# Four projections taken from fp32 to split high and low halves in a tokenizer, attention and channel-mix kernel

## The chip, the cores and the metric

The kernel runs on all 8 cores of one Trainium2 chip. Each core takes 8 of the 64 images, as four pairs, and needs nothing from the others. The metric is the device time of the slowest core in microseconds, the median of several runs.

## The reference, cut to what matters

```python
# x (64, 3, 224, 224): 196 patches of 768 pixels for each image, D = 256
h = einsum('npd,ed->npe', patches, W) + b + pos
n = layernorm(h)
scores = where(causal, einsum('bsd,de,bte->bst', n, qk, n) / 16, -inf)
h = h + einsum('bst,btd,de->bse', softmax(scores), n, ov)
n = layernorm(h)                                  # n_prev: one token earlier, 0 at the first
xr = mu_r * n + (1 - mu_r) * n_prev
xk = mu_k * n + (1 - mu_k) * n_prev
h = h + sigmoid(xr @ W_r) * (square(relu(xk @ W_k)) @ W_v)
```

## The kernel before, in words

A pair of images is one tile of 392 columns (2 x 196 tokens) over 128 partitions, in two halves of the 256 features (c = 0, 1). For each pair a (0 to 3) the work is: the patch product E, from three groups of pixels; turning h into token rows (T) for the statistics; the projection Q with the centred qk; scores S, exponentials, turned and weighted sums Z; the projection O with ov; `second_h`, which adds h and gives h2T; turning it (Y) for the second norm's statistics; then the feed-forward part. In this part `x2_scale` multiplies h2T by a row of 1/std, `x2_shift` adds a row of -mean/std, `previous_r` and `previous_k` write (1 - mu) times the token before, `mix_r` and `mix_k` add mu times x2, the projections R and K follow, `tanh` (which gives the sigmoid), `relu` and `square`, the projection V (`project_kv`), `gating` and `result`, and two stores.

TensorE (PE) takes two kinds of product. `project` (L701) multiplies plain fp32 tiles: Q, R, K and V use it, two matmuls of 392 columns for each output half; the trace has two instructions for each of them. `three_pass` (L695) multiplies tiles that were split into a high part, rounded to the format fp32r, and a low part, the rest: high x high, high x low, low x high. The patch product of pairs 1 to 3 and O use it. A split costs one `copy` (L255) and one `subtract` (L261) for each tile.

Every engine has its order written out by hand, pair by pair, in its block (SyncE, which issues all DMAs; GpSimd, called POOL; ScalarE, ACT; VectorE, DVE; PE). The table `ENGINES` says which of DVE (v), ACT (a) and POOL (g) does each instance of an elementwise step, and `BANKS` gives each product its PSUM bank. Waits are on semaphores that a step raises when done.

The row of 1/std and -mean/std travels so: DVE makes the variance, POOL raises it to the power -1/2 (L493) and multiplies by the negative mean (L495), PE turns the result to a line (`line_of_y`), ACT or DVE copies it from PSUM, SyncE stores it to HBM and reads it back on 128 partitions (`row_y`). Pair 3 takes the row straight from PE instead. In the feed-forward part xr, xk and kk have two buffers each, and `gate` has one for each pair.

Of the kernel before, what the change touches and what calls it, by code (L numbers as in the profile page):

```python
# [21 lines left out]
F32R = mybir.dt.float32r  # L22
# [40 lines left out]
}  # L63
WARM_BANK = 0
TURNED_X, TURNED_Y = (0,), (3,)
CARRIED_X = (1, 2, 3)
CARRIED_Y = (0, 1, 2)
HRING = 1
# [3 lines left out]
    "wp_high": "aavavv", "wp_low": "ggvgvv", "pat_high": "aavaaavav", "pat_low": "vvvgggggg", "embed_T": "vavvvavv",  # L72
    "ht_done": "aavavvaa", "q_done": "aavavaav", "p_normal": "vvavaavaaavaavva", "pt_done": "aaaaaaaavvvvaaaa",
    "z_high": "aaaaaaaa", "x2_scaled": "vvvggvvv", "x2_done": "gvvvvvvv", "prev_r": "vavaaava", "prev_k": "aavaaaaa",
    "relu_done": "vaavavva", "kk_done": "avavaaaa", "result_done": "ggvvvggv", "ov_high": "a", "ov_low": "g",
    "x_row_copied": "a", "x_line_copied": "vva", "y_line_copied": "vaa",
# [31 lines left out]
def block_kernel(nc, x, Wp, qk, ov, Wr, Wk, Wv, columns, out):  # L108
    with ExitStack() as ctx:
# [21 lines left out]
        row_mean = sb("row_mean", [128, DC])  # L131
        Wp_w = sb("Wp", [128, PC, D])
# [68 lines left out]
        stored = [sem(f"stored{c}") for c in range(DC)]  # L201
# [42 lines left out]


# [38 lines left out]
        def high_part(eng, a, c, pairs, full, tile, made, product, done):  # L284

            eng.wait_ge(*made.done(a, c))
            if a - HRING in pairs:
                eng.wait_ge(*product.done(a - HRING, DC - 1))
            copy(eng, tile[a % HRING][:, c, :], full[a % 2][:, c, :]).then_inc(done.sem(a, c), 1)

        def low_part(eng, a, c, full, tile, made, done):

            eng.wait_ge(*made.done(a, c))
            o = full[a % 2][:, c, :]
            subtract(eng, o.bitcast(F32R), o, tile[a % HRING][:, c, :]).then_inc(done.sem(a, c), 1)
# [126 lines left out]
        def square(eng, a, c):  # L422
            o = kk[a % 2][:, c, :]
# [4 lines left out]
        def result(eng, a, c):  # L428
            o = gate[a][:, c, :]
# [4 lines left out]
        def _(sp):  # L434
# [10 lines left out]
            def weight(n):  # L445
                sp.dma_start(whole[n][:], (qk, ov, Wr, Wk, Wv)[n]).then_inc(w_came[n], 16)
# [503 lines left out]
```

## Time and profile before

| what | value |
|---|---|
| time, median of 3 runs | 126.26 us (126.07 to 127.82) |
| time of the profiled execution | 126.17 us |
| its span on the slowest core (2) | 124.2 us |
| spans of the 8 cores | 122.0 to 124.2 us |
| granted TensorE clock, 8 cores | 0.996 to 1.000 |
| HBM read, written | 8.58 MB, 1.62 MB |

The span runs from the first to the last instruction of a core. The execution's own time is 2.0 us longer. A busy time is the sum of what an engine's instructions cover; matmuls overlap, so what one costs in a row of them is the distance of their starts and not its duration. VectorE's instructions overlap a little too.

### The profile page before, as it was taken

To read this page: it belongs to the slowest core of one execution; us is meant where nothing else is said; L and a number is where in the kernel's file an instruction comes from. 1 tells how busy PE (TensorE), PEld (TensorE's weight loads), DVE (VectorE), ACT (ScalarE), POOL (GpSimd) and SP (SyncE) were. 2 spreads that over 40 slices of the span, in tenths; PEclk is the share of its full clock that TensorE was granted. 3 is DMA by queue.
4 is the path that set the end of the run, shared out by engine and by line. 5 is a ranking of instruction groups with operands and counts; after the bars stand their busy time and mean duration, and the time that the engine had idled before them with its cause. 6 is when DMAs were issued, how large, how long until landed. Compare 5 with 4: busy or idle time off the path is not lost.

```text
span 124.2 us, 1807 instructions; the slowest of 8 cores (122.0 to 124.2 us)
## 1 busy us (share of the span) xinstructions
PE 116.4 (94%) x582; PEld 89.2 (72%) x582; DVE 82.9 (67%) x236; ACT 47.9 (39%) x120; POOL 34.8 (28%) x44
## 2 busy tenths in 40 slices
PE   4999999999999999999999999989999899799980
PEld 4854659878989969998589998966765465355530
DVE  0022599635269994079875868999999999702952
ACT  4111373561054026075950366352134839330400
POOL 5222001597007871000030300342413734000060
PEclk9999999999999999999999999999999999999999
DMA  4999999940000000300002004001222010100143
GB/s 109 165 257 277 309 310 321 345 140 0 0 0 0 3 5 1 81 21 0 0 5 33 17 14 116 8 0 30 101 83 46 0 65 0 65 5 0 72 183 133
DMA packets 5888, 10.31 MB, mean 83 GB/s; under 512 B 850, under 2 KB 3704, under 8 KB 5880
## 3 DMA queue, kind: packets, MB, share of 16 engines
q1 hardware_dynamic: 5880, 10.21, 28.0%
q8 instruction: 5, 0.08, 0.3%
q14 instruction: 3, 0.02, 0.1%
HBM read 8.58 MB, written 1.62 MB: 82 GB/s over the span
## 4 chain that ended last, share of the span: by engine, by line
PE 44%; DVE 27%; DMA 13%; ACT 5%; issue 5%; SPq 3%; POOL 1%; DVEq 0%
PE bank L705 16%; DMA Wp<-in_tok_W 5%; PE bank L697 4%; PE bank L698 4%; PE bank L699 4%; DMA row_y<-stored_line_y 4%; PE bank L814 4%; PE bank L793 3%; DMA row_x<-stored_line_x 3%; PE bank L721 3%; DVE xk L647 3%; ACT P L527 3%; DVE x L396 3%; PE bank L746 2%; DVE xr L647 2%
## 5 line engine op out<-in xcount | busy, mean ns | idle before, releaser
L527 ACT ACTIVATE P<-P,neg_max 98x98 f32<-98x98 f32 (+1 forms) x16 | 6.5, 410 | 23.4 <-DVE neg_max L629 23.4
L705 PE MATMUL bank<-xr,Wr 128*128 128x392 f32 x32 | 11.7, 497 | 0.7 <-DVE xr L647 0.7
L705 PE MATMUL bank<-hT,qk 128*128 128x392 f32 x32 | 11.7, 498 | 0.0
L705 PE MATMUL bank<-xk,Wk 128*128 128x392 f32 x32 | 11.4, 495 | 0.3 <-DVE xk L647 0.3
L705 PE MATMUL bank<-kk,Wv 128*128 128x392 f32 x32 | 10.9, 493 | 0.0
L793 PE MATMUL bank<-hT,q 128*98 128x98 f32 (+1 forms) x64 | 10.0, 295 | 0.0
L814 PE MATMUL bank<-PT,ht 98*128 98x196 f32 (+1 forms) x64 | 10.0, 304 | 0.0
L814 PEld LDWEIGHTS bank<-PT,ht 98*128 98x128 f32 x64 | 9.4, 191 | 0.3 <-issue 0.2
L659 DVE SCALAR_TENSOR_TENSOR gate<-gate,bank 128x392 f32<-128x392 f32 x8 | 4.5, 558 | 7.6 <-PE bank L705 7.6
L746 PE MATMUL bank<-pix,Wp 128*128 128x392 f32 x24 | 9.3, 537 | 0.1
L705 PEld LDWEIGHTS bank<-xk,Wk 128*128 128x128 f32 x32 | 6.0, 190 | 4.7 <-issue 0.6
L431 POOL TENSOR_TENSOR gate<-gate,h2T 128x392 f32<-128x392 f32 x4 | 4.4, 1094 | 17.1 <-DVE gate L659 17.1
L705 PEld LDWEIGHTS bank<-xr,Wr 128*128 128x128 f32 x32 | 5.8, 190 | 4.7 <-DVE xr L647 1.3
L705 PEld LDWEIGHTS bank<-kk,Wv 128*128 128x128 f32 x32 | 6.0, 190 | 4.3
L488 POOL TENSOR_TENSOR rstd<-var_epsX,minus_half 98x4 f32<-98x4 f32 x4 | 4.1, 1014 | 17.2 <-DVE var_epsX L604 17.2
L622 DVE CUSTOM_DVE_ANT_0 P<-bank,row_x,rstd 98x98 f32<-98x98 f32 (+1 forms) x16 | 5.4, 368 | 4.9 <-DMA row_x<-stored_line_x 4.3
L793 PEld LDWEIGHTS bank<-hT,q 128*98 128x98 f32 x64 | 8.4, 166 | 0.1
L255 DVE CAST WpH<-Wp 128x256 fp32r<-128x256 f32 x3 | 1.1, 359 | 10.8 <-DMA Wp<-in_tok_W 10.8
L493 POOL TENSOR_TENSOR rstd_shift<-var_epsY,minus_half 98x4 f32<-98x4 f32 x4 | 4.8, 1192 | 12.3 <-DVE var_epsY L604 12.3
L705 PEld LDWEIGHTS bank<-hT,qk 128*128 128x128 f32 x32 | 5.7, 190 | 3.3 <-DVE qk L579 0.4
L746 PEld LDWEIGHTS bank<-pix,Wp 128*128 128x128 f32 x24 | 4.8, 213 | 4.2 <-DMA Wp<-in_tok_W 1.3
L315 DVE TENSOR_SCALAR hT<-bank,cols 128x392 f32<-128x392 f32 x6 | 3.7, 621 | 4.5 <-PE bank L699 3.9
(137 smaller groups left out, 271.4 us busy)
## 6 DMA issues: line engine op xcount, KB each, us to landing
pix<-in_x SPq DMA_DIRECT2D x9, 392.0 KB, 7.4
out<-gate SPq DMA_DIRECT2D x8, 196.0 KB, 1.9
pix<-in_x SPq DMA_DIRECT2D x6, 196.0 KB, 5.1
row_y<-stored_line_y SPq DMA_DIRECT2D x3, 392.0 KB, 4.7
Wp<-in_tok_W SPq DMA_DIRECT2D x6, 128.0 KB, 5.3
row_x<-stored_line_x SPq DMA_DIRECT2D x3, 150.1 KB
qk<-in_attn_qk SPq DMA_DIRECT2D x1, 256.0 KB, 6.0
ov<-in_attn_ov SPq DMA_DIRECT2D x1, 256.0 KB, 7.8
```

The costliest lines, as they stand in the source:

```text
L493: pool.tensor_tensor(inverse, var_eps["Y"][a][:], minus_half[:], ALU.pow).then_inc(rstd_y.sem(a), 1)
L527: act.activation(P[a % 2][:, i, b], P[a % 2][:, i, b], ACT.Exp, bias=neg_max[a][:, i, h:h + 1], scale=1.0, accum_out=row_sum[a][:, i, h:h ...
L622: dve.tensor_tensor_reduce(P[a % 2][:, i, b], bank("S", a, i)[0:TT, b], row_x[a % 2][:, i * T:i * T + (h + 1) * TT], rstd[a][:, n:n + 1], ...
L647: dve.scalar_tensor_tensor(o, tokens(a, c), mu[:, c:c + 1], o, ALU.mult, ALU.add).then_inc(done.sem(a), 1)
L659: dve.scalar_tensor_tensor(o, o, 1.0, bank("V", a, c)[:, 0:PAIR], ALU.add, ALU.mult).then_inc(gated.sem(a), 1)
L697: pe.matmul(o, lh, rh, start=first, stop=False)
L698: pe.matmul(o, lh, rl, start=False, stop=False)
L699: return pe.matmul(o, ll, rh, start=False, stop=last)
L705: mm = pe.matmul(o[:, 0:PAIR], weight[:, c, e], data[:, c, :], start=c == 0, stop=c == DC - 1)
L746: mm = pe.matmul(bank("E", 0, m)[:, 0:PAIR], Wp_w[:, n, m * 128:(m + 1) * 128], pix[n // 2][:, n % 2, :], start=n == 0, stop=n == PC - 1)
L793: pe.matmul(bank("S", a, i)[0:TT, query_block(h)], q[a % 2][:, c, qs], hT[a][:, c, ks], start=c == 0, stop=False)
L814: mm = pe.matmul(bank("Z", a, m)[:, i * T + k * TT:(i + 1) * T], ht[a][:, 2 * i + k, e], PT[a % 2][:, i, key_block(k)], start=k == 0, stop ...
```

## The change

- Q, R, K and V are made by `project_split`, six fp32r matmuls for an output half. For that the weights are split once (`weight_high_part`, `weight_low_part`; numbers 0, 2, 3, 4 are qk, Wr, Wk, Wv), and h, xr, xk and kk are split for every pair and half (`hidden_high`, `hidden_low`, `r_high_part` and so on): 32 high and 32 low parts of 392 columns.
- The column means of qk and ov come from one matmul on the sum of the two 128-row chunks (`chunk_sum`), instead of two matmuls.
- The second norm's shift is made on VectorE (`shift_of_y`), no longer on POOL.
- Wr, Wk and Wv are loaded into the storage of the patch weights, once these have been used and split.
- xr, xk, kk have one buffer and their split halves one; `gate` has two for four pairs, so `tanh` of pairs 2 and 3 waits until the result of pair 0 and 1 has been stored.
- All hand-written orders, the bank table and the engine table are new.

```diff
-    "relu_done": "vaavavva", "kk_done": "avavaaaa", "result_done": "ggvvvggv", "ov_high": "a", "ov_low": "g",
+    "relu_done": "aaaaavaa", "kk_done": "aaaaavaa", "result_done": "ggggggvv", "ov_high": "a", "ov_low": "v", "added": "vg",
...
+HT_RING, Q_RING, GATE_RING = 4, 2, 2
+FULL_RING = {"xr": 1, "xk": 1, "kk": 1}
...
-        whole = [sb(name, [128, DC, D]) for name in ("qk", "ov", "Wr", "Wk", "Wv")]
+        whole = [sb(name, [128, DC, D]) for name in ("qk", "ov")] + [Wp_w[:, 2 * g:2 * g + 2, :] for g in range(PG)]
+        high = {n: sb(f"w{n}H", [128, DC, D], F32R) for n in WEIGHTS_SPLIT}
+        low = {n: sb(f"w{n}L", [128, DC, D], F32R) for n in WEIGHTS_SPLIT}
+        hH, hL = split("h", [128, DC, PAIR])
+        xr_s = split("xr", [128, DC, PAIR])
+        xk_s = split("xk", [128, DC, PAIR])
+        kk_s = split("kk", [128, DC, PAIR])
...
+        def chunk_sum(eng, n):
+            eng.wait_ge(w_came[n], 16)
+            eng.tensor_tensor(chunks_added[:, n, :], whole[n][:, 0, :], whole[n][:, 1, :], ALU.add).then_inc(added.sem(0, n), 1)
...
+        def hidden_high(eng, a, c):
+            eng.wait_ge(*embed_T.done(a, c))
+            if a - 1 in WEIGHTS_SPLIT[0]:
+                eng.wait_ge(*q_made.done(a - 1, DC - 1))
+            copy(eng, hH[:, c, :], hT[a][:, c, :]).then_inc(h_high.sem(a, c), 1)
+
+        def hidden_low(eng, a, c):
+            eng.wait_ge(*h_high.done(a, c))
+            subtract(eng, hL[:, c, :], hT[a][:, c, :], hH[:, c, :]).then_inc(h_low.sem(a, c), 1)
+
+        def high_part(eng, a, c, full, parts, made, product, done):
             eng.wait_ge(*made.done(a, c))
+            if a >= 1:
+                eng.wait_ge(*product.done(a - 1, DC - 1))
+            copy(eng, parts[0][:, c, :], full[a % len(full)][:, c, :]).then_inc(done.sem(a, c), 1)
+
+        def low_part(eng, a, c, full, parts, made, done):
             eng.wait_ge(*made.done(a, c))
+            subtract(eng, parts[1][:, c, :], full[a % len(full)][:, c, :], parts[0][:, c, :]).then_inc(done.sem(a, c), 1)
...
+            if a >= len(o):
+                eng.wait_ge(*freed.done(a - len(o), c if len(o) == 1 else DC - 1))
+            scaled_copy(eng, by_image(o[a % len(o)][:, c, :]), x2[a % 2][:, c, :, 0:T], factor[:, c:c + 1]).then_inc(done.sem(a, c), 1)
...
-                pool.wait_ge(*rstd_y.done(a, 0))
-                pool.tensor_tensor(shift, neg_mean[a][:], inverse, ALU.mult).then_inc(shift_y.sem(a), 1)
...
+                if a >= GATE_RING:
+                    act.wait_ge(stored[a % 2][c], 16 * ((a - GATE_RING) // 2 + 1))
+                act.activation(gate[a % GATE_RING][:, c, :], bank("R", a, c)[:, 0:PAIR], ACT.Tanh, scale=0.5).then_inc(tanhed.sem(a), 1)
...
-                for c in range(DC):
-                    mm = pe.matmul(bank("M", 0, n)[:, 0:D], average[:], whole[n][:, c, :], start=c == 0, stop=c == DC - 1)
+                pe.matmul(bank("M", 0, n)[:, 0:D], average[:], chunks_added[:, n, :], start=True, stop=True).then_inc(means, 1)
...
                 pe.wait_ge(*mixed_k.done(a, DC - 1))
-                project(bank("K", a, m), m, Wk_w, xk[a % 2]).then_inc(k_made.sem(a), 1)
+                if a == 0:
+                    pe.wait_ge(*w_low.done(0, 3))
+                wait(pe, *k_low.parts(a, 0, 1))
+                project_split(bank("K", a, m), m, (high[3], low[3]), xk_s).then_inc(k_made.sem(a), 1)
```

How the orders move shows at two places. The first is POOL, before: its part from the second norm of pair 0 on (`x20` and `x21` are the two x2 buffers, `rstd_shift` the pair of rows to be turned, `gate0` the gate of pair 0).

```order
L493 TENSOR_TENSOR rstd_shift0<-var_epsY0,minus_half 98x4
L495 TENSOR_TENSOR rstd_shift0<-neg_mean0,rstd_shift0 98x4
L396 TENSOR_TENSOR x20<-x20,row_y0 128x2x196
L493 TENSOR_TENSOR rstd_shift1<-var_epsY1,minus_half 98x4
L495 TENSOR_TENSOR rstd_shift1<-neg_mean1,rstd_shift1 98x4
L493 TENSOR_TENSOR rstd_shift2<-var_epsY2,minus_half 98x4
L495 TENSOR_TENSOR rstd_shift2<-neg_mean2,rstd_shift2 98x4
L387 TENSOR_TENSOR x21<-h2T1,row_y1 128x2x196
L387 TENSOR_TENSOR x20<-h2T2,row_y0 128x2x196
```

POOL after the change, from the first x2 multiplication of pair 0 on (`xkL`, `xrL`, `kkL` are low parts, L278 is `subtract`):

```order
L455 TENSOR_TENSOR x20<-h2T0,row_y0 128x2x196
L464 TENSOR_TENSOR x20<-x20,row_y0 128x2x196
L278 TENSOR_TENSOR xkL<-xk0,xkH 128x392
L278 TENSOR_TENSOR xrL<-xr0,xrH 128x392
L278 TENSOR_TENSOR xkL<-xk0,xkH 128x392
L455 TENSOR_TENSOR x21<-h2T1,row_y1 128x2x196
L570 TENSOR_TENSOR rstd_shift2<-var_epsY2,minus_half 98x4
L464 TENSOR_TENSOR x21<-x21,row_y1 128x2x196
L278 TENSOR_TENSOR xrL<-xr0,xrH 128x392
L278 TENSOR_TENSOR xkL<-xk0,xkH 128x392
L278 TENSOR_TENSOR xrL<-xr0,xrH 128x392
```

Between the first x2 multiplication and the last low part that V of pair 3 needs, POOL has 20 wide instructions now (4 of x2, 13 low parts, 3 results), and had 5 (3 of x2, 2 results).

The second place is VectorE around the shift of pair 1's x2 and the statistics of pair 3, after the change (L739 is the mix, L676 the statistics, L272 `copy`):

```order
L739 SCALAR_TENSOR_TENSOR xk0<-x21,cols,xk0 128x392
L733 TENSOR_TENSOR h2T3<-bank2,hT3 128x392
L272 COPY line_y0<-bank6 8x98
L278 TENSOR_TENSOR kkL<-kk0,kkH 128x392
L739 SCALAR_TENSOR_TENSOR xk0<-x21,cols,xk0 128x392
L676 BN_STATS statY3<-bank4 98x6
L739 SCALAR_TENSOR_TENSOR xr0<-x21,cols,xr0 128x392
L676 BN_STATS statY3<-bank4 98x6
L278 TENSOR_TENSOR xkL<-xk0,xkH 128x392
L676 BN_STATS statY3<-bank5 98x6
```

And before, VectorE from the first x2 multiplication on (L387 scales, L396 shifts, L594 to L604 are the variance):

```order
L387 TENSOR_TENSOR x20<-h2T0,row_y0 128x2x196 x2
L588 BN_STATS statY1<-bank1 98x6 x2
L396 TENSOR_TENSOR x20<-x20,row_y0 128x2x196
L594 TENSOR_TENSOR mean_gap<-statY1 98x4
L595 SCALAR_TENSOR_TENSOR m2_eps<-statY1 98x4
L597 SCALAR_TENSOR_TENSOR minus_mean_twice<-statY1 98x4
L599 SCALAR_TENSOR_TENSOR mean_gap<-mean_gap 98x4
L602 TENSOR_SCALAR neg_mean1<-minus_mean_twice 98x4
L604 SCALAR_TENSOR_TENSOR var_epsY1<-m2_eps,mean_gap 98x4
```

Low parts of kk, xk and xr now stand between the mixes, most of them with both inputs in SBUF. From the first x2 multiplication to the last low part of kk, VectorE has 16 mixes, 8 scalings and shifts with rows in SBUF, 11 low parts and 1 square: 36 wide instructions with both inputs in SBUF. It also has 4 scalings and shifts with rows in PSUM, 4 of ZL, 4 of h2T, 5 gatings, 8 statistics, 6 high parts, 2 previous-token products, 1 relu and some small ones.

## Rows read from the trace of the kernel before

**Rows 1.** The page, busy time, share of the span and instructions by engine.
```profile
PE 116.4 (94%) x582; PEld 89.2 (72%) x582; DVE 82.9 (67%) x236; ACT 47.9 (39%) x120; POOL 34.8 (28%) x44
```

**Rows 2.** Windows: busy time of each engine, PEclk, DMA share, GB/s.
```profile
14.00:24.00 10.00, 9.71 (x49) 7.80 (x48) 8.86 (x21) 5.40 (x9) 1.40 (x2) 1.00 0.99 327
44.00:54.00 10.00, 10.00 (x67) 8.88 (x66) 5.00 (x24) 3.27 (x12) 2.21 (x3) 1.00 0.15 34
77.90:108.10 30.20, 28.56 (x121) 19.20 (x120) 29.89 (x74) 14.04 (x29) 11.25 (x11) 1.00 0.14 41
```

**Rows 3.** Timeline of PE: start, duration, instructions.
```profile
19.37 0.34 PE L698 MATMUL bank<-pat0L,WpH 128*128 128x392 f32 x1
...
23.30 0.34 PE L699 MATMUL bank<-pat1H,WpL 128*128 128x392 f32 x1
...
91.80 2.80 PE L705 MATMUL bank<-xr,Wr 128*128 128x392 f32 x8
94.44 1.48 PE L705 MATMUL bank<-xk,Wk 128*128 128x392 f32 x4
...
112.55 8.06 PE L705 MATMUL bank<-kk,Wv 128*128 128x392 f32 x24
```

**Rows 4.** The chain that ended last, two pieces: start, duration, what.
```profile
14.48 0.88 PE bank L739 x4
...
107.18 13.45 PE bank L705 x40
```

**Rows 5.** Timeline of the first row of the second norm, to the first x2.
```profile
70.98 0.25 DVE L255 COPY line_y<-bank 8x98 f32<-8x98 f32 x1
...
72.45 0.35 SPq L466 DMA_DIRECT2D row_y<-stored_line_y  x1
...
77.91 1.04 DVE L387 TENSOR_TENSOR x<-h2T,row_y 128x392 f32<-128x392 f32 x2 [0.20 <-issue]
```

**Rows 6.** Timeline of VectorE and POOL, places where both run.
```profile
38.10 1.87 POOL L261 TENSOR_TENSOR pat0L<-pix,pat0H 128x784 fp32r<-128x784 f32 x1 [7.70 <-DVE pat0H L255]
38.13 1.86 DVE L599 SCALAR_TENSOR_TENSOR mean_gap<-mean_gap 98x4 f32<-98x4 f32 x1
39.92 1.87 POOL L261 TENSOR_TENSOR pat1L<-pix,pat1H 128x784 fp32r<-128x784 f32 x1
40.02 1.78 DVE L604 SCALAR_TENSOR_TENSOR var_epsX<-m_eps,mean_gap 98x4 f32<-98x4 f32 x1
...
99.53 1.01 POOL L431 TENSOR_TENSOR gate<-gate,h2T 128x392 f32<-128x392 f32 x1
99.90 1.60 DVE L647 SCALAR_TENSOR_TENSOR xk<-x,cols,xk 128x392 f32<-128x392 f32 x2
104.13 1.92 DVE L647 SCALAR_TENSOR_TENSOR xk<-x,cols,xk 128x392 f32<-128x392 f32 x2
104.28 1.34 POOL L431 TENSOR_TENSOR gate<-gate,h2T 128x392 f32<-128x392 f32 x1 [3.74 <-DVE gate L659]
```

**Rows 7.** Timeline of VectorE and POOL, the same kinds with the other idle.
```profile
84.42 1.02 DVE L261 TENSOR_TENSOR ZL<-bank,ZH 128x392 fp32r<-128x392 f32 x2
93.93 1.16 DVE L647 SCALAR_TENSOR_TENSOR xr<-x,cols,xr 128x392 f32<-128x392 f32 x2
83.09 1.42 DVE L588 BATCH_NORM_STATS2 statY<-bank 98x6 f32<-98x256 f32 x4
92.40 0.42 DVE L258 TENSOR_SCALAR xr<-x,rest 128x392 f32<-128x392 f32 x1
118.72 1.01 POOL L431 TENSOR_TENSOR gate<-gate,h2T 128x392 f32<-128x392 f32 x1 [13.11 <-DVE gate L659]
```

**Rows 8.** Timeline and DMA issues of the end: last gating, result, store.
```profile
120.72 0.56 DVE L659 SCALAR_TENSOR_TENSOR gate<-gate,bank 128x392 f32<-128x392 f32 x1 [0.75 <-PE bank L705]
121.31 0.57 DVE L431 TENSOR_TENSOR gate<-gate,h2T 128x392 f32<-128x392 f32 x1
...
out<-gate SPq DMA_DIRECT2D x8, 196.0 KB, 1.9
```

More of the change, by code:

```diff
@@ L282, in ov_low_part, with weight_high_part, weight_low_part @@
             subtract(eng, ov_s[1][:], ov_w[:], ov_s[0][:]).then_inc(ov_low.sem(0), 1)
-        def high_part(eng, a, c, pairs, full, tile, made, product, done):
+        def weight_high_part(eng, n):
+            if n == 0:
+                eng.wait_ge(centred[0], DC)
+            elif n == 4:
+                eng.wait_ge(halved, 1)
+            else:
+                eng.wait_ge(w_came[n], 16)
+            copy(eng, high[n][:], whole[n][:]).then_inc(w_high.sem(0, n), 1)
+        def weight_low_part(eng, n):
+            first = WEIGHTS_SPLIT[n][0]
+            if first > 0:
+                eng.wait_ge(*{0: q_made, 2: r_made, 3: k_made, 4: kv_made}[n].done(first - 1, DC - 1))
+            eng.wait_ge(*w_high.done(0, n))
+            subtract(eng, low[n][:], whole[n][:], high[n][:]).then_inc(w_low.sem(0, n), 1)
@@ L445, in weight @@
             def weight(n):
+                if n >= 2:
+                    for m in range(DC):
+                        sp.wait_ge(*embedded[m].done(0, n - 2))
+                    wait(sp, *wp_low.parts(0, 2 * (n - 2), 2 * (n - 2) + 1))
                 sp.dma_start(whole[n][:], (qk, ov, Wr, Wk, Wv)[n]).then_inc(w_came[n], 16)
@@ new lines, in _ @@
+            r_high_part(act, 0, 0); z_high_part(act, 3, 0); z_high_part(act, 3, 1); k_high_part(act, 0, 1); relu(act, 0, 0)
+            square(act, 0, 0); previous_k(act, 1, 0); relu(act, 0, 1); kk_high_part(act, 0, 0); k_high_part(act, 1, 0)
+            previous_k(act, 1, 1); previous_r(act, 1, 0); previous_r(act, 1, 1); k_high_part(act, 1, 1); square(act, 0, 1)
+            tanh(0, 0); kk_high_part(act, 0, 1); tanh(0, 1); r_high_part(act, 1, 1); relu(act, 1, 0); square(act, 1, 0)
+            relu(act, 1, 1); square(act, 1, 1); kk_high_part(act, 1, 0); previous_r(act, 2, 0); tanh(1, 0)
@@ new lines, in _ @@
+            previous_k(act, 2, 1); previous_r(act, 2, 1); k_high_part(act, 2, 0); tanh(1, 1); r_high_part(act, 2, 0)
+            k_high_part(act, 2, 1); r_high_part(act, 2, 1); previous_r(act, 3, 0); previous_k(act, 3, 0)
+            previous_k(act, 3, 1); relu(act, 2, 0); previous_r(act, 3, 1); square(act, 2, 0); kk_high_part(act, 2, 0)
+            r_high_part(act, 3, 0); kk_high_part(act, 2, 1); tanh(2, 0); r_high_part(act, 3, 1); relu(act, 3, 0)
+            square(act, 3, 0); relu(act, 3, 1); square(act, 3, 1); kk_high_part(act, 3, 1); tanh(2, 1); tanh(3, 0); tanh(3, 1)
@@ L693, in _ @@
+            square(dve, 2, 1); mix_r(3, 1); gating(0, 1); kk_low_part(dve, 2, 1); gating(1, 0); gating(1, 1)
+            r_low_part(dve, 3, 0); r_low_part(dve, 3, 1); gating(2, 0); kk_high_part(dve, 3, 0); kk_low_part(dve, 3, 0)
+            kk_low_part(dve, 3, 1); gating(2, 1); gating(3, 0); result(dve, 3, 0); gating(3, 1); result(dve, 3, 1)
         @block.tensor
@@ L782, in project_q @@
                 wait(pe, *embed_T.parts(a, 0, 1))
+                if a in WEIGHTS_SPLIT[0]:
+                    pe.wait_ge(*w_low.done(0, 0))
+                    wait(pe, *h_low.parts(a, 0, 1))
+                    project_split(bank("Q", a, m), m, (high[0], low[0]), (hH, hL)).then_inc(q_made.sem(a), 1)
+                    return
                 project(bank("Q", a, m), m, qk_w, hT[a]).then_inc(q_made.sem(a), 1)
@@ L845, in project_r @@
                 pe.wait_ge(*mixed_r.done(a, DC - 1))
-                project(bank("R", a, m), m, Wr_w, xr[a % 2]).then_inc(r_made.sem(a), 1)
+                if a == 0:
+                    pe.wait_ge(*w_low.done(0, 2))
+                wait(pe, *r_low.parts(a, 0, 1))
+                project_split(bank("R", a, m), m, (high[2], low[2]), xr_s).then_inc(r_made.sem(a), 1)
             def project_k(a, m, *free):
@@ L859, in project_kv @@
                 wait(pe, *kk_done.parts(a, 0, 1))
-                project(bank("V", a, m), m, Wv_w, kk[a % 2]).then_inc(kv_made.sem(a), 1)
+                if a == 0:
+                    pe.wait_ge(*w_low.done(0, 4))
+                wait(pe, *kk_low.parts(a, 0, 1))
+                project_split(bank("V", a, m), m, (high[4], low[4]), kk_s).then_inc(kv_made.sem(a), 1)
             pe.wait_ge(ident_made, 1)
```

265 lines of the change are left out of this document (143 added, 122 removed), and 28 rows, old and new, of the table BANKS.

## Prediction, made before the changed kernel was timed

> **What bounds the kernel now.** I read the page's busy times first [rows 1]: PE is busy 116.4 of 124.2 us, VectorE 82.9, ScalarE 47.9, POOL 34.8. As shares of the whole span they say that PE is the bound and that three engines have room. Then I read the windows [rows 2], since the change puts its work into one stage. At 44 to 54 us PE is full and VectorE half idle. From 77.9 to 108.1 us, the feed-forward part, VectorE is busy 29.89 of 30.20 us, and PE 28.56. Both are full there. Last came the chain of waits: its last long piece is 13.45 us of PE alone from 107.18 us on, 40 fp32 instructions [rows 4]. So PE bounds the first 75 us and the last 14; in between it is held up by VectorE as much as by itself. A shorter product pays in full in the first and last stretch, and in the middle only if its operands come as fast.
>
> **What PE gains.** Two output halves of an fp32 projection go from 91.80 to 94.44 us, eight instructions, so 1.32 us for one half [rows 3]. In the patch product, 22 starts from 19.37 to 23.30 us are 0.179 us apart, so six passes take 1.07 us. The saving is 0.25 us for a half; with 4 projections, 4 pairs and 2 halves, 32 x 0.25 = 8.0 us. The column means took 0.88 us for one weight [rows 4] and take half: two weights save 0.9 us. PE loses 8.9 us in all, and adds no waits in the first stage that its own work does not cover, but for one: ScalarE now makes both halves of h and both high parts of pair 0 in turn, where VectorE and ScalarE shared two instructions. I take 0.8 us for that (about one and a half instructions of ScalarE), between 0 and 2.
>
> **When the feed-forward part starts.** Its first x2 needs the first row of the second norm: the copied line stands at 70.98 us, the load is issued at 72.45, the first x2 starts at 77.91 [rows 5]. On PE the line of pair 0 comes after less work now: 8 halves of Q at 0.25 and the means, 2.9 us, and 0.8 us less for what was moved past it (scores and turning of pairs 3 and 2 behind it, O of pair 1 ahead of it). So 77.9 - 3.7 + 0.8 = 75.0 us. The other engines have room until then: VectorE gets about 8 us more by the same counts, and half of 44 to 54 us was idle. The shift moved to VectorE costs a small instruction, hidden in the same way. The weights that wait for the patch weights' storage are issued behind pixels into a DMA queue that is 0.99 full from 14 to 24 us [rows 2] and are used at 80 us, so I cost them at nothing.
>
> **What the operands cost.** VectorE alone, from the first x2 to the last low part of kk: 16 mixes at 0.58 (two take 1.16 [rows 7]) are 9.3 us; 37 others of 392 columns at 0.51 (two take 1.02) are 18.9; 8 statistics at 0.35 are 2.8; 8 high parts and previous-token products at 0.34 are 2.7; small ones and the rest 2.3. Together 36.0 us. The same stretch of the kernel before is the 30.2 us of [rows 2], to the last square. That is 6 us more, against a start 2.9 us sooner. Were this all, VectorE would end at 111.0.
>
> But POOL takes part now. The trace shows what two such engines do to each other [rows 6]. A variance step of 4 columns takes 1.86 us instead of about 0.16 and ends with POOL's 1.87 us low part that began 0.03 us before it; the next, 1.78 us, ends with POOL's next. Two mixes take 1.60 and 1.92 us beside a POOL result, and 1.16 without one; and POOL's result takes 1.34 us at 104.28, where it waits for a mix, and 1.01 alone [rows 7]. Instructions of VectorE that read one input from PSUM show nothing of the kind. So a VectorE instruction with both inputs in SBUF and a wide POOL instruction exclude each other, for the whole of the one that came first. Their times add. VectorE has 36 of them in the stretch: 16 x 0.58 + 20 x 0.51 = 19.5 us, and two variance chains and shifts, 1.2 us. POOL has 20 wide ones at 1.01, 20.2 us. The sum is 40.9 us, and longer than VectorE's own 36.0: this pair of engines, and neither alone, is the bound.
>
> The 40.9 us hold only if the resource is never idle, which means that all of VectorE's other work, 36.0 - 20.7 = 15.3 us, lies beside POOL's. From below the loss is nothing, from above all 15.3 us. POOL has 20.2 us to lie beside, so it is nearer the lower end; but both engines take their work in a fixed order, and wait for ScalarE's high parts and for single buffers of xr, xk and kk. I take a third, 5.1 us.
>
> The Trainium skill bears on this in "SBUF — State Buffer", section "Who interferes with whom". By it the lock takes in copies, casts and tensor_scalar of fp32 from SBUF to SBUF as well, since those use both ports. No row here shows such a pair wide against wide. By that rule the 8 high parts and previous-token products of VectorE would join the sum, 8 x 0.34 = 2.7 us, an estimate, and the time would be 131.3 us.
>
> **The end.** After the last low part of kk, PE makes two halves of V, 2.1 us, then gating 0.56, result 0.57 and the store: from 121.88 us to the span's end at 124.2 are 2.3 us [rows 8]. Together 5.6 us. Before, 112.55 to 120.6 us was V of three pairs in a row; now only V of pair 3 is behind the last operand.
>
> **The sum.** 75.0 + 40.9 + 5.1 + 5.6 = 126.6 us of span, and 2.0 us around it as in the profiled execution (126.17 against 124.2): 128.6 us. The profiled execution lies 0.1 us below the median of 126.26, so no correction. The bounds of the same sum: without any exclusion 75.0 + 36.0 + 5.6 + 2.0 = 118.6; with none of VectorE's other work covered 138.8.
>
> **Rivals.**
>
> *PE decides, and the kernel is faster.* If VectorE and POOL interleave with little loss, or if the exclusion is weaker than the rows suggest, PE's 8.9 us come out in full: 126.17 - 8.9 = 117.3, and VectorE's own work says 118.6. A little friction gives 117 to 122. For it: PE is 94% busy, and the exclusion is seen in only some five places of the kernel before, with short queues. Against it: in each of them the victim ended with the other engine's instruction.
>
> *The single buffers and the gate decide, and the kernel is slower still.* Tanh of pair 2 waits for the store of pair 0, tanh of pair 3 for the store of pair 1. POOL makes these results, behind its low parts. A late result costs 1.01 on POOL, 1.9 us of store [rows 8], then tanh, gating, result: each of two steps in a row adds about 4 us if POOL is the late one. ScalarE is in order, so relu and square of pair 3 stand behind the waiting tanh of pair 2. It decides from the point at which POOL's result of pair 0 ends after about 112 us. Price 3 to 7 us on top: 132 to 136. For it: I lay the first result at 108 to 110 us, near that point.
>
> *Half of it.* PE's gain and the engines' loss meet between 122 and 126 us, no change.
>
> *TensorE's clock.* It is granted 1.00 in all windows with PE over 90% busy. PE will be about 65% busy in the feed-forward part. If it falls to the lower of its two levels, 1.2 GHz, the last product of two halves takes 4.3 instead of 2.1 us and others come later by as much: 133 to 138. Nothing in the trace shows it.
>
> **How the numbers follow.** The forecast, exclusion decides, 0.42, with its own range 125 to 133. PE decides 0.25. Gate and buffers 0.20. Half of it 0.08. Clock 0.05. A difference under 2% (123.7 to 128.8 us) is about what a measurement of this kernel can't tell from no change. Faster by over 2%: 0.25. Within: 0.08 and half of the forecast, together 0.29. Slower: the other half of the forecast, the gate and the clock, 0.46. The range that leaves out a tenth on each side is 119.0 to 136.0.
>
> **What would show it.** Right: mixes and low parts on VectorE of 1.0 us and more beside POOL instructions from 75 to 118 us; VectorE over 95% busy there by the trace, POOL over 50%; PE under 75% busy, with its waits on low parts; first x2 near 75 us; six passes still 1.07 us. Wrong: PE over 90% busy after 80 us; or the last low part of kk before 113 us; or ScalarE idle in front of tanh with a store as the releaser for more than 3 us, which would be the second rival; or the first x2 later than 78 us, which would mean that the loss began earlier than I say.

## The result: 2.4% slower, and the profile after

The changed kernel takes 129.82 us (median of 4 runs, 129.42 to 129.98), against 126.26 us for the kernel before on the same chip (three runs, 126.07 to 127.82). The ratio of the means is 1.024, with a 95% interval of 1.014 to 1.034: slower, though whether by more than 2% these runs don't say. Except for experiments 3 and 11, times and ratios in this text are of executions in the fast state; in the slow one the cores of a die show a lower granted clock and the time is longer, as in a fourth run of the kernel before (140.93 us). The forecast was 128.6 us, slower. The profiled execution took 129.42 us, with a span of 127.6.

The page, busy time by engine, as [rows 1]:

```profile
PE 109.1 (86%) x642; PEld 98.4 (77%) x642; DVE 103.7 (81%) x261; ACT 63.1 (49%) x151; POOL 60.5 (47%) x62
```

PE lost 7.3 us of busy time (8.9 us of work were forecast to go), and VectorE gained 20.8. The windows, as [rows 2]; the second row contains the first, and the last two are the feed-forward part, from VectorE's first x2 to its last low part:

```profile
14.00:24.00 10.00, 8.88 (x49) 7.89 (x48) 8.96 (x14) 6.47 (x13) 4.17 (x3) 1.00 1.01 331
14.00:44.00 30.00, 25.92 (x157) 24.03 (x157) 27.59 (x54) 14.82 (x33) 17.42 (x12) 1.00 0.41 136
44.00:54.00 10.00, 10.00 (x67) 9.62 (x66) 9.11 (x32) 4.60 (x13) 2.76 (x2) 1.00 0.10 16
77.86:108.00 30.14, 24.14 (x142) 22.09 (x141) 29.54 (x68) 18.16 (x39) 19.24 (x17) 1.00 0.11 28
108.00:121.40 13.40, 10.77 (x57) 9.53 (x55) 13.15 (x21) 8.56 (x19) 9.65 (x8) 1.00 0.17 63
```

and the kernel before from 14 to 44 us:

```profile
14.00:44.00 30.00, 29.54 (x161) 25.03 (x160) 21.35 (x51) 11.61 (x21) 13.12 (x8) 1.00 0.41 132
```

From 14 to 44 us PE is now idle for 4.1 us, where it was idle for 0.5. From 77.86 us on VectorE is busy 98% of the time, POOL 66%, PE 80%. The chain of waits says the same by engine, on the page of the kernel before and on that of the changed one:

```profile
PE 44%; DVE 27%; DMA 13%; ACT 5%; issue 5%; SPq 3%; POOL 1%; DVEq 0%
...
DVE 45%; PE 31%; issue 7%; DMA 6%; SPq 5%; POOL 2%; ACT 1%; DVEq 0%
```

PE's waits in the feed-forward part (who waited, for whom, us in all, times, longest):

```profile
PE bank L794 <- DVE xkL L278: 3.8, 3, 1.6
PE bank L818 <- DVE h2T L733: 2.2, 2, 1.5
```

Three waits for the low part of xk are the largest of them. What holds VectorE is seen in its timeline (start, duration, line, operation):

```profile
87.95 1.11 DVE L464 TENSOR_TENSOR x<-x,row_y 128x392 f32<-128x392 f32 x1
88.99 1.11 DVE L272 CAST xrH<-xr 128x392 fp32r<-128x392 f32 x1
...
90.63 0.55 DVE L733 TENSOR_TENSOR h2T<-bank,hT 128x392 f32<-128x392 f32 x1
...
91.93 1.39 DVE L739 SCALAR_TENSOR_TENSOR xk<-x,cols,xk 128x392 f32<-128x392 f32 x1
```

and POOL's timeline over the same time:

```profile
87.64 1.02 POOL L570 TENSOR_TENSOR rstd_shift<-var_epsY,minus_half 98x4 f32<-98x4 f32 x1 [1.13 <-DVE var_epsY L692]
88.63 1.25 POOL L464 TENSOR_TENSOR x<-x,row_y 128x392 f32<-128x392 f32 x1
90.18 1.41 POOL L278 TENSOR_TENSOR xrL<-xr,xrH 128x392 fp32r<-128x392 f32 x1 [0.30 <-DVE xrH L272]
91.54 1.36 POOL L278 TENSOR_TENSOR xkL<-xk,xkH 128x392 fp32r<-128x392 f32 x1
```

The cast at 88.99 us, against 0.35 for the same cast at 95.79, ends 0.2 us after POOL's instruction. The mix at 91.93 us, 0.58 alone by [rows 7], takes 1.39. The sum of a PSUM bank and hT at 90.63 us lies wholly beside POOL's low part and takes its usual 0.55. The start of the stage, as [rows 5], in the timeline of POOL and VectorE:

```profile
76.91 1.01 POOL L455 TENSOR_TENSOR x<-h2T,row_y 128x392 f32<-128x392 f32 x1
...
77.86 0.56 DVE L455 TENSOR_TENSOR x<-h2T,row_y 128x392 f32<-128x392 f32 x1
```

and the copy of the first line of the second norm, from which the row of this x2 comes:

```profile
70.92 0.24 DVE L272 COPY line_y<-bank 8x98 f32<-8x98 f32 x1
```

The end, as [rows 8], on VectorE:

```profile
119.63 1.76 DVE L278 TENSOR_TENSOR kkL<-kk,kkH 128x392 fp32r<-128x392 f32 x2
121.31 0.55 DVE L751 SCALAR_TENSOR_TENSOR gate<-gate,bank 128x392 f32<-128x392 f32 x1
122.95 0.56 DVE L751 SCALAR_TENSOR_TENSOR gate<-gate,bank 128x392 f32<-128x392 f32 x1 [1.09 <-PE bank L796]
...
124.62 0.57 DVE L503 TENSOR_TENSOR gate<-gate,h2T 128x392 f32<-128x392 f32 x1
```

Against [rows 5, 8] the feed-forward part starts at nearly the same time as before (77.86 on VectorE, 77.91 before), and the last result is 3.3 us later (124.62 against 121.31). So all of the loss lies behind 77.9 us, and none of what PE saved ahead of it shows as time.

### The profile page after: what moved, and what is told of

Its sections match the earlier page's. It is cut to its first block, busy times and chain, and to the rows that moved or that the text cites. A ratio compares the mean times of both kernels' runs of the same rounds, so it can differ in the third digit from the quotient of the medians.

```text
span 127.6 us, 2071 instructions; the slowest of 8 cores (126.0 to 127.6 us)
## 1 busy us (share of the span) xinstructions
PE 109.1 (86%) x642; PEld 98.4 (77%) x642; DVE 103.7 (81%) x261; ACT 63.1 (49%) x151; POOL 60.5 (47%) x62
## 4 chain that ended last, share of the span: by engine, by line
DVE 45%; PE 31%; issue 7%; DMA 6%; SPq 5%; POOL 2%; ACT 1%; DVEq 0%
PE bank L794 6%; DMA pix<-in_x 6%; PE bank L914 5%; PE bank L795 5%; PE bank L796 5%; PE bank L893 5%; DVE xr L739 4%; DVE x L464 3%; DVE hH L272 3%; DVE xk L739 3%; PE bank L818 3%; DVE pat0L L278 2%; DVE statY L676 2%; DVE statX L672 2%; SPq L550 2%
## 5 line engine op out<-in xcount | busy, mean ns | idle before, releaser
L272 DVE CAST WpH<-Wp 128x256 fp32r<-128x256 f32 x4 | 1.2, 294 | 10.0 <-DMA Wp<-in_tok_W 10.0
L278 POOL TENSOR_TENSOR xkL<-xk,xkH 128x392 fp32r<-128x392 f32 x5 | 6.2, 1234 | 6.1 <-ACT xkH L272 4.8
L503 POOL TENSOR_TENSOR gate<-gate,h2T 128x392 f32<-128x392 f32 x6 | 7.5, 1273 | 3.0 <-DVE gate L751 3.0
L794 PE MATMUL bank<-xkH,w3H 128*128 128x392 f32 x16 | 5.7, 356 | 3.8 <-DVE xkL L278 3.8
L278 POOL TENSOR_TENSOR xrL<-xr,xrH 128x392 fp32r<-128x392 f32 x5 | 6.7, 1340 | 3.9 <-ACT xrH L272 3.6
L794 PE MATMUL bank<-kkH,w4H 128*128 128x392 f32 x16 | 5.7, 357 | 1.5 <-DVE kkL L278 0.9
L278 POOL TENSOR_TENSOR hL<-hT,hH 128x392 fp32r<-128x392 f32 x3 | 3.2, 1065 | 7.6 <-ACT hH L272 7.6
L278 POOL TENSOR_TENSOR WpL<-Wp,WpH 128x256 fp32r<-128x256 f32 x5 | 3.6, 729 | 6.5 <-DVE WpH L272 4.4
L739 DVE SCALAR_TENSOR_TENSOR xk<-x,cols,xk 128x392 f32<-128x392 f32 x8 | 6.6, 848 | 0.1
L818 PE MATMUL bank<-ident,h2T 128*98 128x128 f32 x32 | 4.5, 275 | 2.2 <-DVE h2T L733 2.2
L275 ACT ACTIVATE xk<-x,rest 128x392 f32<-128x392 f32 x7 | 4.2, 614 | 3.9 <-DVE x L464 3.9
```

The source lines that it names most:

```text
L278: return eng.tensor_tensor(o, full, f32(high), ALU.subtract)
L503: eng.tensor_tensor(o, o, h2T[a][:, c, :], ALU.add).then_inc(result_done.sem(a, c), 1)
L739: dve.scalar_tensor_tensor(o, tokens(a, c), mu[:, c:c + 1], o, ALU.mult, ALU.add).then_inc(done.sem(a), 1)
L794: pe.matmul(o, lh, rh, start=first, stop=False)
L818: mm = pe.transpose(o[0:TT, at:at + 128], tile[:, c, t * TT:(t + 1) * TT], ident[:])
```

## Experiments

Twelve measurements, on four chips; each is compared with the kernel before on its own chip, and where no ratio stands none could be formed. The diffs show the changed calls alone.

**1. POOL's low parts of the feed-forward part cut to 4 columns.** The other 388 columns of these 13 low parts are left out, and their tiles cleared at the start.

```diff
-subtract(eng, parts[1][:, c, :], full[a % len(full)][:, c, :], parts[0][:, c, :])
+n = slice(0, 4 if eng is nc.gpsimd else PAIR)
+subtract(eng, parts[1][:, c, n], full[a % len(full)][:, c, n], parts[0][:, c, n])
```

> The changed kernel, with the 13 low parts of xr, xk and kk that POOL makes cut from 392 to 4 columns (the rest of the low tiles is set to zero once at the start, and not computed). Order, waits, VectorE's and TensorE's work stay. Theory A, exclusion: POOL and VectorE exclude each other on instructions that need a second path to SBUF, so removing some 13 us of POOL's time lets VectorE's stretch from the first x2 to the last low part of kk fall from 43.4 us to about 38; time 129.8 - 5 = about 125, and VectorE's mixes come down to 0.6 us each. Theory B, volume: VectorE is slow because it has too much to do; POOL's length does not matter; 129 to 130. Theory C, single buffers: shorter low parts free buffers and operands sooner, worth 1 to 2 us, with the mixes' durations unchanged; 128 to 129.

Measured: 125.4 us (four runs, 124.76 to 125.9), ratio 0.993 (0.987 to 0.999). The timeline of VectorE, with the mix that took 1.39 us in the changed kernel in the middle:

```profile
78.41 0.56 DVE L456 TENSOR_TENSOR x<-h2T,row_y 128x392 f32<-128x392 f32 x1
...
92.11 0.63 DVE L742 SCALAR_TENSOR_TENSOR xk<-x,cols,xk 128x392 f32<-128x392 f32 x1
...
115.71 1.75 DVE L278 TENSOR_TENSOR kkL<-kk,kkH 128x392 fp32r<-128x392 f32 x2
```

The stretch is 39.05 us (78.41 to 117.46) instead of 43.5 (77.86 to 121.39). VectorE has exactly the same instructions in both. The whole stretch in one window, changed kernel and this one:

```profile
77.86:121.40 43.54, 34.91 (x197) 31.62 (x195) 42.69 (x88) 26.73 (x57) 28.89 (x24) 1.00 0.13 39
...
78.41:117.46 39.05, 33.64 (x194) 31.49 (x192) 38.06 (x88) 26.57 (x55) 17.74 (x24) 1.00 0.15 43
```

VectorE's 88 instructions cover 42.69 us in one and 38.06 in the other, while its idle time stays about the same, 0.8 and 1.0 us. So the gain is not from operands or buffers that came sooner: the instructions themselves are shorter. POOL's 13 wide low parts alone cost VectorE 4.5 us, and without them the time is back at that of the kernel before, or 0.7% under it.

**2. The same 13 low parts on VectorE.**

```diff
-"k_low": "gggvgvgv", "r_low": "ggvgggvv", "kk_low": "vvgggvvv"
+"k_low": "vvvvvvvv", "r_low": "vvvvvvvv", "kk_low": "vvvvvvvv"
```

> The changed kernel, with POOL's 13 low parts of xr, xk and kk given to VectorE, each near the place where its high part is ready. Nothing is left out. Theory A, exclusion: VectorE gains 13 x 0.51 = 6.6 us of work and loses the waiting for 13 wide POOL instructions, about 6 us; time 129 to 131. Theory B, volume: VectorE's stretch grows by the 6.6 us in full; 136 to 137. Theory C, single buffers: a low part comes 0.5 us sooner once VectorE reaches it, but its fixed order delays it; 131 to 134.

Measured: 132.97 us, ratio 1.055 (1.049 to 1.062), between the first theory and the second. The stretch is 46.1 us on the slowest core (78.13 to 124.21). But this core's granted clock was lower there than in the changed kernel. The windows of core 0, the slowest, and of core 7:

```profile
78.00:124.00 46.00, 38.74 (x198) 36.05 (x196) 44.51 (x100) 26.62 (x56) 13.48 (x11) 0.89 0.13 36
...
77.39:123.11 45.72, 34.79 (x198) 31.71 (x196) 44.20 (x100) 26.92 (x56) 15.31 (x11) 1.00 0.13 36
```

On core 0 PE waited for VectorE twice for more than 2 us, and behind each wait the clock was 0.50, the lower of its two levels, for some us. The second of these:

```profile
109.61 0.66 PE L794 MATMUL bank<-xkH,w3H 128*128 128x392 f32 x1 [2.61 <-DVE xkL L278]
```

Core 7, at a clock of 1.00, has a stretch of 45.7 us, so the clock is 0.4 us of the 46.1. VectorE took on 13 x 0.51 = 6.6 us, and the stretch grew by 2.6 us on core 0 and 2.2 on core 7. So 4.0 to 4.4 us came back, close to the 4.5 of experiment 1. The exclusion is real, and POOL's help is still worth more than it costs: without it VectorE has too much work by itself.

**3. R, K and V back to plain fp32.** Their splits go, xr, xk and kk have two buffers again; Q in three passes, the chunk sums and the shared storage stay. PE got waits at ten places that keep a PSUM bank from being written too early.

```diff
-project_split(bank("R", a, m), m, (high[2], low[2]), xr_s)
+project(bank("R", a, m), m, Wr_w, xr[a % 2])
```

(and so for K and V)

> The changed kernel with R, K and V back in plain fp32 (no split of xr, xk, kk and of their weights; two buffers each for xr, xk, kk again; ten waits on PE that the low parts had made needless). Q stays in three passes, the chunk sum, the shift on VectorE, the storage and the orders stay. Theory A', VectorE's own work plus 0.34 us of port waiting for each low part of POOL: the stretch from the first x2 to the last operand of V falls from 43.4 to 28 to 32 us, PE takes 6 us more and is the bound again from 85 us on; 123 to 126. If the loss ahead of the feed-forward part decides (the first x2 at 77.9 us instead of 75.0), the time stays above 127.

Measured: 127.51 us (127.3 to 128.4) against 128.01 before on that chip (127.57 to 128.54): no difference that these runs can tell. The expected 123 to 126 us did not come; the other branch, over 127, did. The stretch from its first x2 to the start of VectorE's last square, and this x2:

```profile
77.70:108.70 31.00, 28.77 (x124) 19.71 (x123) 26.62 (x65) 15.21 (x31) 6.92 (x7) 1.00 0.10 33
```

```profile
77.70 0.55 DVE L452 TENSOR_TENSOR x<-h2T,row_y 128x392 f32<-128x392 f32 x1
```

VectorE has room again, and PE is the fuller of the two. The core of this profile had a granted clock of 0.88 from 14 to 44 us. The splits of R, K and V, with the single buffers that came with them, are what makes the kernel slower than before. What Q's passes save ahead of 77.7 us doesn't reach the end here either.

**4. Q back to plain fp32.** R, K and V stay in three passes.

> The changed kernel with Q back in plain fp32 (no split of h and of the centred qk, one more wait on PE). Everything else stays. PE takes 2 us more ahead of the feed-forward part, VectorE loses 6 instructions there, ScalarE 8 and POOL 3. Theory A', the early loss comes from VectorE's casts and low parts that stand behind POOL's patch parts: the idle time of PE from 14 to 44 us (4.1 us) shrinks to about 2, so that Q in three passes bought nothing; 129 to 131, within 1% of the changed kernel. Theory D, Q's product is worth its 2 us: 131 to 132.

Measured: 129.67 us, ratio 1.013 (1.009 to 1.018). The window from 14 to 44 us, and below it VectorE's first x2 in the timeline:

```profile
14.00:44.00 30.00, 29.79 (x156) 26.22 (x155) 24.66 (x51) 14.46 (x32) 16.82 (x10) 0.88 0.42 135
```

```profile
77.63 0.55 DVE L455 TENSOR_TENSOR x<-h2T,row_y 128x392 f32<-128x392 f32 x1
```

With 2 us more work, and at a granted clock of 0.88 besides, PE is full there, and the first x2 comes no later than the 77.86 us with Q in three passes. Q's passes save PE time that it then spends waiting for operands. The changed kernel itself was not run on this chip; its ratio was 1.024 and 1.019 on two others.

**5. One cast of the early part from VectorE to ScalarE.** In the changed kernel VectorE's cast of h stands for 4.05 us behind POOL:

```profile
29.86 4.05 DVE L272 CAST hH<-hT 128x392 fp32r<-128x392 f32 x1
```

POOL's timeline at that time, changed kernel:

```profile
27.54 2.50 POOL L565 TENSOR_TENSOR rstd<-var_epsX,minus_half 98x4 f32<-98x4 f32 x1 [1.26 <-DVE var_epsX L692]
30.01 1.85 POOL L278 TENSOR_TENSOR pat1L<-pix,pat1H 128x784 fp32r<-128x784 f32 x1
31.83 1.87 POOL L278 TENSOR_TENSOR pat0L<-pix,pat0H 128x784 fp32r<-128x784 f32 x1
```

```diff
-hidden_high(dve, 1, 0)
+hidden_high(act, 1, 0)
```

> The changed kernel with one cast moved: the high part of h of pair 1's first half goes from VectorE, where it took 4.05 us behind two wide POOL instructions, to ScalarE. Theory A', the port: PE's wait of 1.45 us for 1/std of pair 1 goes or is halved, the first x2 comes about 1 to 2 us sooner, and since VectorE's stretch behind it keeps its length, the time falls by as much; 128 to 129. If the 4.05 us were not the port but a wait for data, the cast on ScalarE is as late and the time stays at 129.8.

Measured: 130.28 us, ratio 1.017 (1.012 to 1.022); the expected gain did not come, and the first x2 starts at 78.9 us. VectorE's timeline:

```profile
30.59 4.23 DVE L272 CAST w4H<-Wp 128x512 fp32r<-128x512 f32 x1
34.74 2.63 DVE L278 TENSOR_TENSOR hL<-hT,hH 128x392 fp32r<-128x392 f32 x1
```

and POOL's:

```profile
30.87 1.85 POOL L278 TENSOR_TENSOR pat1L<-pix,pat1H 128x784 fp32r<-128x784 f32 x1
32.68 1.86 POOL L278 TENSOR_TENSOR pat0L<-pix,pat0H 128x784 fp32r<-128x784 f32 x1
```

The block passed to the instruction that was next in line, the cast of a weight, and the one after it. It belongs to POOL's row of wide instructions and not to the cast that happened to stand there, nor to a wait of that cast for its data.

**6. Four gate buffers instead of two,** two of them in pixel buffers that are free by then.

```diff
-HT_RING, Q_RING, GATE_RING = 4, 2, 2
+HT_RING, Q_RING, GATE_RING = 4, 2, 4
```

> The changed kernel with four gate buffers instead of two (the third and fourth lie in pixel buffers that are free by then), so that no tanh waits for a store. Theory A': tanh of pairs 2 and 3 waited 1.0 and 0.6 us for stores in the trace, beside VectorE's last low parts, so the gain is under 1 us; 129 to 130. Theory C, gate and single buffers decide: ScalarE's order is freed, 3 us or more; 126 to 127.

Measured: 130.05 us, ratio 1.015 (1.012 to 1.019), against 130.16 and 1.019 (1.013 to 1.025) for experiment 7, on another chip. ScalarE's last instructions, in the timeline of this kernel:

```profile
120.74 0.50 ACT L614 ACTIVATE pix<-bank 128x392 f32<-128x392 f32 x1 [0.69 <-PE bank L796]
121.81 0.50 ACT L614 ACTIVATE pix<-bank 128x392 f32<-128x392 f32 x1 [0.57 <-PE bank L796]
```

and in the changed kernel:

```profile
120.27 0.50 ACT L614 ACTIVATE gate<-bank 128x392 f32<-128x392 f32 x1 [0.96 <-DMA out<-gate]
121.38 0.50 ACT L614 ACTIVATE gate<-bank 128x392 f32<-128x392 f32 x1 [0.61 <-DMA out<-gate]
```

The waits for stores go, and waits for PE's product stand in their place. The gate buffers cost nothing that these runs can tell, and the 3 us or more of the rival did not come.

**7. The changed kernel again, on another chip,** as a base for experiments 8 to 10.

> The changed kernel once more, unchanged, beside the kernels of this call, since the runs of the last call lay on a chip where the kernel before took 128.0 us. All theories: ratio to the kernel before 1.02 to 1.03.

Measured: 130.16 us, ratio 1.019 (1.013 to 1.025).

**8. The kernel before with the chunk sums alone.**

```diff
-pe.matmul(bank("M", 0, n)[:, 0:D], average[:], whole[n][:, c, :], start=c == 0, stop=c == DC - 1)
+pe.matmul(bank("M", 0, n)[:, 0:D], average[:], chunks_added[:, n, :], start=True, stop=True)
```

> The kernel before with one part of the change alone: the column means of qk and ov from one matmul on added chunks (the sums on VectorE and POOL, both idle at that moment). PE loses 0.9 us of work ahead of and beside the centring that Q of pair 0 waits for. If PE is the bound in the first stretch, as the rows of the kernel before say, 0.5 to 0.9 us are saved, ratio 0.993 to 0.996; if VectorE's chain of centring and patch parts is the bound there, nothing, 0.998 to 1.002.

Measured: 128.60 us (nine runs), ratio 1.007 (1.003 to 1.011), slightly slower. PE's timeline, on core 4:

```profile
14.72 0.79 PE L744 MATMUL bank<-chunks_added,average 128*128 128x256 f32 x2 [0.71 <-DVE chunks_added L275]
...
18.09 0.79 PE L744 MATMUL bank<-chunks_added,average 128*128 128x256 f32 x2 [1.53 <-POOL chunks_added L275]
```

and on core 0 of the kernel before (experiment 11), at the same granted clock of 0.81:

```profile
17.59 1.31 PE L739 MATMUL bank<-ov,average 128*128 128x256 f32 x4 [1.34 <-DMA ov<-in_attn_ov]
```

0.45 us of PE's work are saved at each weight, and waits of 0.71 and 1.53 us stand in front. But before the second weight PE already waited 1.34 us, for its load. The first instruction of Q starts at 18.70 us here and at 18.73 there. So these rows show why nothing is gained; where the 0.7% go they don't show.

**9. The kernel before with V of pairs 1 to 3 in three passes,** its split tiles in the storage of patches that are done; V of three pairs stands in a row at the end there [rows 3].

> The kernel before with only V of pairs 1 to 3 in three passes. High parts on ScalarE and low parts on VectorE stand in the last 16 us, where both engines are mostly idle; POOL takes none but the weight's. Split tiles lie in the patch parts' storage, each pair its own. Theory A', three passes pay where the operands' cost lies beside idle engines: PE's last stretch shrinks by 6 x 0.25 = 1.5 us, ratio 0.987 to 0.991. If splitting costs as much wherever it stands: 1.00 or more.

Measured: 127.93 us (ten runs), ratio 1.003 (1.000 to 1.007); the expected gain of about 1% did not come. V of three pairs now takes 6.8 us (113.85 to 120.6, core 5) instead of 8.06. What became of it shows in POOL's timeline, here on core 5:

```profile
120.60 2.33 POOL L452 TENSOR_TENSOR gate<-gate,h2T 128x392 f32<-128x392 f32 x2 [13.37 <-DVE gate L681]
```

and on the same core of the kernel before (experiment 11):

```profile
119.10 1.01 POOL L431 TENSOR_TENSOR gate<-gate,h2T 128x392 f32<-128x392 f32 x1 [13.10 <-DVE gate L659]
120.42 1.01 POOL L431 TENSOR_TENSOR gate<-gate,h2T 128x392 f32<-128x392 f32 x1 [0.30 <-DVE gate L659]
```

The products end faster than POOL makes the results from them: its two results stand back to back and end at 122.93 us, where VectorE's last result of the kernel before ended at 122.26. V also began 0.9 us later on that core (113.85 against 112.92), at a granted clock of 0.83 from 14 to 28 us against 0.95. So V saves 1.3 us, begins 0.9 us later, and its results end 0.9 us later behind PE's last product than before. Neither of the two was taken away in a run of its own.

**10. Both of these.**

> The kernel before with both: column means from added chunks and V of pairs 1 to 3 in three passes. The two savings lie in the first and the last stretch and should add: ratio 0.980 to 0.987. If the middle, where VectorE is full from 78 to 108 us, absorbs the first one: the same as V alone, 0.987 to 0.991.

Measured: 129.49 us, ratio 1.013 (1.007 to 1.019). It is 0.9 us above the chunk sums alone; nothing here suggests that the two help each other.

**11 and 12. The kernel before for a profile of its own, and the changed kernel with the column means as before.**

> The kernel before, unchanged, for a profile beside the others. Three kernels with a small edit of it (chunk sums, V of three pairs, both) and the changed kernel itself showed a granted clock of 0.81 or less from 14 to 28 us, while the first profile of the kernel before shows 1.00 there and a time of 126.2 us. Theory A: the clock of that stretch belongs to the chip and the execution, so this profile shows 0.8 to 0.95 there too, a time of 127.5 to 128.5 us, and PE's shorter V section of the V edit (about 1.5 us) was eaten by nothing else than a later start of the last stages. Theory B: the edits cause the drop: then the clock is 1.00 from 14 to 28 us and the time 126 to 127 us.

> The changed kernel with the column means made as before, from two products with the halves of each weight, without the two chunk sums. Theory A: the chunk sums put one instruction of VectorE and one of POOL in front of PE's means, and PE waited 0.7 and 1.5 us for them when they were added to the kernel before; they cost the early part more than the 0.9 us of PE they save, so the first x2 comes 0.3 to 1.2 us sooner than 77.9 us and the time falls by 0.3 to 1 us, to 1.2 to 1.7% above the kernel before. Theory B: the early part is held by the exclusion of VectorE and POOL elsewhere (casts behind low parts at 30 us), the chunk sums lie beside it: first x2 within 0.3 us of 77.9, the time the same or up to 0.9 us longer.

The kernel before: 128.94 us (127.81 to 129.74; its other runs on that chip have a median of 128.64). Cores 0 to 3 had a mean granted clock of 0.976 to 0.978 in the profiled execution, cores 4 to 7 of 0.987 to 0.994. The windows of 14 to 28 us of cores 0, 2 and 4, unchanged kernel:

```profile
14.00:28.00 14.00, 12.66 (x62) 11.15 (x61) 9.60 (x22) 6.92 (x11) 5.86 (x4) 0.81 0.85 285
...
14.00:28.00 14.00, 12.90 (x67) 10.75 (x66) 9.92 (x23) 8.06 (x13) 5.59 (x4) 1.00 0.86 283
...
14.00:28.00 14.00, 13.04 (x64) 10.85 (x65) 9.53 (x22) 7.66 (x12) 5.06 (x4) 0.95 0.87 285
```

The lower clock in that stretch comes without any edit, from core to core. So it takes none of the edits of experiments 8 to 10 to cause it, and single instructions of profiles from different chips are compared with that in mind.

Without the chunk sums the changed kernel took 130.38 us (129.59 to 130.62). The kernel before ran at a lower clock on cores 0 to 3 of this chip, so no ratio is formed from its times; on cores 4 to 7 the spans of the profiled executions are 127.3 to 127.8 us without the chunk sums and 123.1 to 124.7 for the kernel before. In the first two profiles the same four cores had 126.0 to 127.6 for the changed kernel and 122.0 to 123.5 for the kernel before. VectorE's first x2 starts at 78.06 us against 77.86. So the second theory is the better one: within some tenths of a us the chunk sums neither help nor hurt the changed kernel, whose early part is held up elsewhere.

## Why the prediction came out

The forecast of 128.6 us lies 0.8 us below the profiled execution, in four terms:

- **Start of the feed-forward part: 75.0 forecast, 77.86 measured on VectorE** (76.91 on POOL). This is the step that failed. The early loss, "I take 0.8 us for that, between 0 and 2", was a guess about ScalarE's order, and "the other engines have room until then" was taken for granted. Measured, PE's idle time from 14 to 44 us went from 0.5 to 4.1 us, 3.6 us more where 0.8 were forecast, and that is nearly all of the 2.9. The waits with a named cause are 1.9 us for the low part of the patches, 1.4 and 0.3 for POOL's rstd and 0.4 for ScalarE's h. Behind 44 us nothing more is lost: the first line of the second norm is copied at 70.92 us, as before (70.98), and from there to VectorE's first x2 it takes 6.9 us in both kernels. Experiment 4 gives Q's 2 us back to PE and the first x2 stays where it was: Q's gain goes into that idle time. What lengthens the early part is argued and not shown. Casts and low parts stand behind POOL's there, as the 4.05 us cast does; VectorE also has more to do, busy for 27.6 of 30 us against 21.4; the one move tried, experiment 5, gained nothing, and no run took POOL's early low parts away.
- **The feed-forward part: 46.0 forecast, 43.5 measured.** The mechanism was right, its size not. By the forecast's own terms, taking 13 instructions of 1.01 us out of the 46.0 leaves VectorE's own 36.0 as the bound, and a little friction: 8 to 10 us less. Experiment 1 gave 4.5, or 0.34 us of VectorE's time for each low part of POOL. POOL also had 5 results in the stretch and not 3 (the first at 108.79 us), so the sum was too large in spite of a count that was too small. POOL's low part waits as well (1.34 us for xr instead of 1.01), and while it runs VectorE often has an instruction with a PSUM input, such as the one at 90.63 us. What is left after experiment 1, 39.05 against VectorE's own 36.0, is left to POOL's other wide instructions (x2 and results), waits for ScalarE, and what a share of the 36.0 may be off; these were not taken apart.
- **The end: 5.6 forecast, 6.2 measured**, from 121.39 to the end of the span. The gating of pair 3's first half waits 1.09 us for PE's product (the row at 122.95), and VectorE makes gating and result of both halves in turn.
- **Around the span: 2.0 forecast, 1.8 measured.**

So 2.9 - 2.5 + 0.6 - 0.2 = 0.8 us: two errors of over 2 us stand against each other. That the time came so close was luck; the sign was not, since experiment 1 removes the mechanism and the loss with it.

**The windows named ahead.** VectorE 98% busy (over 95% forecast), POOL 66% (over 50%), PE 80% (under 75%, missed: it is idle for 8.6 of 43.5 us). Low parts and mixes at 1.1 to 1.9 us beside POOL, and waits of PE on low parts, are there. A pass is still 0.18 us from start to start.

**The rule on casts.** That a cast waits like an instruction with two inputs is what the 1.11 us cast at 88.99 us shows, and the 4.05 us cast of experiment 5. The Trainium skill says in "SBUF — State Buffer", section "Who interferes with whom", that casts can take the lock too. The trace agrees with it, with 1.11 us against 0.35. The 2.7 us that I worked out for it would have made the feed-forward part 48.7 us instead of the measured 43.5: the size of the overlap was the larger error there. In the early part I did not ask what casts cost at all.

**The rivals.** PE decides: falls, since in experiment 1 alone, with POOL's low parts out of the way, the time comes back to that of before, and even then not to 117.3. The single buffers and the gate: ScalarE waits for stores for 1.6 us in all in front of tanh, under the 3 us named ahead, and the gate part falls by experiment 6; what the single buffers of xr, xk and kk cost alone was not tried, but with them in place VectorE is idle for only 0.8 us of the stretch. Half of it: falls, the time is above its 122 to 126 us. TensorE's clock: granted 1.00 in all windows of the feed-forward part, so it doesn't explain the loss. It was no empty rival: in experiment 2, where PE waited longer for its operands, it fell. On other chips it falls from 14 to 28 us in the kernel before as well.

## What to carry to other kernels

A product in three passes of fp32r trades PE's time for casts and subtractions, so it can't pay where the vector engines are full in the same stretch: read their windows there and not their share of the span. That it pays where they have room no run here shows; experiment 9, which tried just that, gained nothing. VectorE and POOL are to be counted as one engine for their work with both inputs in SBUF, and for casts. Adding the lengths in full gives too much, though: a low part of POOL of 1.01 us cost VectorE 0.34 us here, with PSUM work of VectorE beside it. Before counting on a shorter product, ask what comes behind it. Q's passes only gave PE more time to wait, and what V's passes saved at the end went into a later start and into the results.

## What the runs showed of the hardware

- A VectorE instruction that waits can wait for several POOL instructions in a row: the cast of experiment 5 was passed over by two of 1.85 and 1.87 us in the changed kernel, and took 4.05 us, where a cast of this size takes 0.35 alone (0.35 us at 95.79 in the changed kernel); with that cast gone the next one took 4.23 us. In both cases POOL's next instruction got in before the waiting one.
- Small POOL instructions are stretched in turn: rstd of 98x4 took 2.50 us beside VectorE's wide low part and casts, and 1.02 us at 87.64.
- The granted clock from 14 to 28 us differs between cores of one execution of the kernel before, 0.81, 0.95 and 1.00, while it is 1.00 on every core of the first profile. It went by pairs of cores: cores 0 and 1 had 0.81 and cores 2 and 3 had 1.00 from 14 to 28 us, and from 112 to 118 us it was the other way round.
- In experiment 2 the clock of core 0 fell to 0.50 behind waits of PE of 2.10 us (before 85.14 us) and 2.61 us (before 109.61 us). One pass then takes 0.33 us from start to start instead of 0.18.
